# A two-layer perceiver on one core: the norm, routing and count steps around the second self-attention are put at other places in the issue order

**Profiler page.** How to read it: one execution, slowest core, us unless ns; L and a number is a source line. 1 busy time by engine, 2 the same in 40 slices (tenths; PEclk the granted TensorE clock), 3 DMA queues, 4 the chain that set the end, 5 groups by cost and what they waited for, 6 DMA issues and landing times. The chain is left out here.

```text
span 1857.1 us, 25717 instructions
## 1 busy us (share of the span) xinstructions
PE 1747.0 (94%) x9446; PEld 1433.3 (77%) x9446; DVE 1168.6 (63%) x2453; ACT 982.4 (53%) x2033; POOL 236.5 (13%) x138
## 2 busy tenths in 40 slices
PE   6999999998999889999999999999899879999996
PEld 4778888876878689999899989887455557778785
DVE  4777777764633427667677766998534446775753
ACT  4666767652243216556566656887332245665552
POOL 0000000000000012113121211222111012221221
PEclk8999999999999999999999999999999879999998
DMA  6222222206600399778687767667500337786721
GB/s 240 80 103 91 92 90 92 90 23 255 227 12 23 112 309 314 237 228 242 189 242 226 235 190 216 185 197 254 197 6 7 121 131 262 248 306 201 275 70 59
DMA packets 147131, 310.01 MB, mean 167 GB/s; under 512 B 11472, under 2 KB 100816, under 8 KB 135440
## 3 DMA queue, kind: packets, MB, share of 16 engines
q1 hardware_dynamic: 145072, 301.85, 49.8%
q0 software_dynamic: 1920, 6.36, 1.1%
HBM read 226.88 MB, written 81.28 MB: 166 GB/s over the span
## 5 line engine op out<-in xcount | busy, mean ns | idle before, releaser
L1120 ACT CAST PTH<-bank 128x512 fp32r<-128x512 f32 x256 | 149.8, 585 | 165.3 <-PE bank L1115 165.3
L1122 DVE TENSOR_TENSOR PTL<-bank,PTH 128x512 fp32r<-128x512 f32 x256 | 175.9, 687 | 95.0 <-ACT PTH L1120 94.1
L1641 DVE TENSOR_TENSOR WS<-EW,WS 128x1024 fp32r<-128x1024 f32 (+1 forms) x120 | 148.3, 1242 | 81.2 <-ACT WS L1638 79.3
L1100 ACT ACTIVATE TT<-TT,MX 128x512 f32<-128x512 f32 x256 | 186.6, 729 | 8.6 <-DVE MX L1090 8.6
L1072 DVE CUSTOM_DVE_ANT_0 TT<-bank,MASK 128x512 f32<-128x512 f32 x256 | 174.0, 681 | 5.9 <-POOL MASK L1053 5.3
L1638 ACT CAST WS<-EW 128x1024 fp32r<-128x1024 f32 (+1 forms) x144 | 139.2, 977 | 61.4 <-PE bank L1658 60.5
L1115 PE MATMUL bank<-IDN,TT 128*128 128x128 f32 x1024 | 155.2, 274 | 3.9 <-DVE RS L1165 2.8
L101 PE MATMUL bank<-BCH,WKT 128*128 128x256 f32 x512 | 149.6, 292 | 5.5 <-DVE BCL L629 4.8
L102 PE MATMUL bank<-BCL,WKT 128*128 128x256 f32 x512 | 146.0, 285 | 0.0
L103 PE MATMUL bank<-BCH,WKT 128*128 128x256 f32 x512 | 146.0, 285 | 0.0
L1141 PE MATMUL bank<-PTH,VG 128*128 128x256 f32 x512 | 142.7, 300 | 0.2 <-DVE PTL L1122 0.2
(11 more groups left out here) (292 smaller groups left out, 4359.8 us busy)
## 6 DMA issues: line engine op xcount, KB each, us to landing
EW<-in_ewg SPq DMA_DIRECT2D x48, 1024.0 KB, 6.0
KST<-tmp_k SPq DMA_DIRECT2D x43, 768.0 KB, 5.5
tmp_k<-EKH SPq DMA_DIRECT2D x128, 256.0 KB, 2.8
EW<-in_ewg SPq DMA_DIRECT2D x24, 768.0 KB, 5.6
CT<-in_ctxT SPq DMA_DIRECT2D x32, 512.0 KB, 3.2
CN<-in_ctxN SPq DMA_DIRECT2D x32, 512.0 KB, 3.2
BCT<-in_ctxT SPq DMA_DIRECT2D x32, 512.0 KB, 3.5
tmp_k<-EKL SPq DMA_DIRECT2D x64, 256.0 KB, 2.9
```

Of the source, the lines that this page charges most:

```text
L1100: t_e[(n, kc)] = tick("act", act.activation(TT[:, sl, cs], TT[:, sl, cs], ACT.Exp, bias=MX[:, n % 4, 5:6], scale=SC1, accum_out=SUM[:, b % ...
L1120: t = tick("act", act.copy(PTH[:, q], bank[bk][:]))
L1122: t = free[bk] = tick("dve", dve.tensor_tensor(PTL[:, q], bank[bk][:], f(PTH[:, q]), ALU.subtract))
L1641: t_lo = tick(low, E[low].tensor_tensor(WS[:, s, 1, 0:n * w], src, f(WS[:, s, 0, 0:n * w]), ALU.subtract))
```

**Old kernel.**

| what | value |
|---|---|
| time of the profiled execution | 1858.68 us |
| its span | 1857.1 us |
| PE / DVE / ACT busy, whole span | 94% / 63% / 53% |
| from 1304 to 1507 us (self-attention and routing) | PE busy 176.52 of 203.00 us, DVE 87.51, ACT 60.67 |
| granted clock of TensorE, same stretch | 0.93 |
| 1310 to 1320 us | granted clock 0.66 |
| 1460 to 1480 us | PE busy 17.49 of 20 us, granted clock 0.83 |
| 1480 to 1500 us | PE busy 15.78 of 20 us, granted clock 0.74 |

**Computes.**

```python
x = x + _L1_xattn_ref(_layernorm(x), ctx_1024, ctx_1024, mask, Wq, Wk, Wv, Wo)
x = x + _L1_attn_ref(_layernorm(x), wq, wk, wv, wo)
x = x + _L1_ffn_ref(_layernorm(x), gate_w, w1, w2, w3)

# _L1_attn_ref
q = apply_rotary_emb(q, cos, sin); k = apply_rotary_emb(k, cos, sin)
scores = jnp.einsum('bhid,bhjd->bhij', q, k) * scale
probs = jax.nn.softmax(jnp.where(causal, scores, -jnp.inf), axis=-1)
out = jnp.einsum('bhij,bhjd->bhid', probs, v)
out = jnp.einsum('btd,od->bto', out.transpose(0, 2, 1, 3).reshape(b, t, -1), wo)

# _L1_ffn_ref
scores = jax.nn.softmax(x2d @ gate_w.T, axis=1)
top_scores, sel = jax.lax.top_k(scores, 2)
counts = jnp.bincount(sel.reshape(-1), length=8)
...
h = silu(xe @ w1[e]) * (xe @ w3[e]); out = out + h @ w2[e]
```

**Change tried.** The statistics of batches 0 to 2 are no longer issued ahead of the last output projection of the cross-attention, but each beside its rows; those of batch 3 come after the projection of Q and K of batch 0. In `attend` the two routing steps between the K transposes and the scores move behind the exponentials, so that each of the five steps comes one place later. A fill is added there for batch 3 and taken from the second fill after the maxima; batch 0 loses its second fill after the exponentials, and its sixth unit comes ahead of the output projection. The counts are made before the tokens are listed, and all four weight splits are issued before the first gathered tokens are scaled and transposed.

```diff
@@ -1254,7 +1254,6 @@
-        t_rate = [norm_rate(b) for b in range(3)]
         while waiting:
             project_out(300)
@@ -1455,10 +1454,7 @@
             tk, kr_free[s] = turn(lambda j: KT2[:, j:j + 4, :], lambda j: KR[:, s, 128 * j:128 * j + 128], 8,
                                   t_kr[b], t_sc, ["act", "dve"])
             if b > 0:
-                route_step()
-            if 0 < b < 3:
                 fill()
-            route_step()
             need("pe", *tq, *tk)
@@ -1483,17 +1479,15 @@
             fill()
             if b == 3:
-                fill()
                 for q in range(4, 10):
                     load_group(q, *yt_readers)
             need("act", t)
             for h in range(16):
                 t = tick("act", act.activation(T2[:, h, :], T2[:, h, :], ACT.Exp, bias=M2[:, 1, h:h + 1], scale=0.125,
                                                accum_out=M2[:, 2, h:h + 1]))
+            route_step()
             fill()
             route_step()
-            if b == 0:
-                fill()
             tp, t_avb = turn(lambda j: P2[:, j:j + 4, :], lambda j: T2[:, j, :], 16, t, None, ["act", "dve"])
@@ -1543,14 +1537,13 @@
-        t_n = [norm_rows(b, t_rate[b]) for b in range(2)] + [None] * 2
-        t_yt[0] = norm_turn(0, t_n[0], 6)
-        t_rate.append(norm_rate(3))
+        t_yt[0] = layernorm(0, 6)
+        t_n = [None] + [norm_rows(1, norm_rate(1))] + [None] * 2
         rest(project(0, 0))
         t_yt[1] = norm_turn(1, t_n[1], 7)
-        for b in range(2, 4):
-            t_n[b] = norm_rows(b, t_rate[b])
+        t_n[2] = norm_rows(2, norm_rate(2))
         rest(project(0, 1))
+        t_n[3] = norm_rows(3, norm_rate(3))
         t_yt[2] = norm_turn(2, t_n[2], 6)
         t_yt[3] = norm_turn(3, t_n[3], 7)
@@ -1590,6 +1583,15 @@
         t_z = tick("pool", pool.memset(YO[1][:], 0.0))
+        need("pe", *t_ind, free[1], t_c)
+        for i in range(4):
+            m = pe.matmul(bank[1][:, 0:8], ONES[:], IND[:, i, :], start=(i == 0), stop=(i == 3))
+        t_n = tick("pe", m)
+        need("dve", t_n)
+        t = tick("dve", dve.tensor_reduce(CNF[:, 0:1], bank[1][0:1, 0:8], AX.X, ALU.max))
+        need("dve", t)
+        tick("dve", dve.tensor_copy(CNT[:, 8:9], CNF[:, 0:1]))
+        t_cnt = free[1] = tick("dve", dve.tensor_copy(CNT[:, 0:8], bank[1][0:1, 0:8]))
@@ -1807,27 +1809,16 @@
         pick(0, 0)
         list_tokens(0, 5)
         pick(0, 1)
-        need("pe", *t_ind, free[1], t_c)
-        ...
-        t_cnt = free[1] = tick("dve", dve.tensor_copy(CNT[:, 0:8], bank[1][0:1, 0:8]))
         list_tokens(1, 6)
-        for i in range(2):
-            split_half(i)
         for eng in ("dve", "pe", "act"):
             load_count(eng, 0)
+        for i in range(NR):
+            split_half(i)
         gather_act(0, 0)
         when("act", 0, lambda: gather_act(0, 1), ("act1",))
         turn_pe(0, 5, "pe")
         turn_act(0, 5)
         turn_dve(0, 5)
-        for i in range(2, NR):
-            split_half(i)
```

**Estimate beforehand.** TensorE in its fixed order was taken as the bound, idle only when waiting for VectorE or ScalarE. Terms of +2, +1.3, +2.4, +4.2, +1.2 and +1.8 sum to +12.9 us; less 2, 1869.5 us, range 1860 to 1877.

**Outcome.** Slower: a run takes 1.1% more time than it did.

The changed kernel took 1877.9 us (median; 1876.48 to 1882.47) against 1858.43 us before: ratio 1.0111, 95% interval 1.0088 to 1.0134, which is 19.5 us by the medians and 20.6 us by the ratio. It is slower, as forecast, but by more: the time lies 8.4 us above the 1869.5 us that was forecast and 0.9 us beyond the upper end of the range.

The account below looks back on a forecast made before the run.

Parts of the forecast that it names:

- The chain behind the exponentials costs 2.4 us in each of batches 1 to 3: Attention: table load, square root, reciprocal, scaling and hand-overs come between last exponential and P transposes, about 2.4 us.
- Batches 1 and 2 lose 1.3 and 2.4 us: Attention: late square root delays the P transposes; batch 1 gives back about 1 us ahead of its scores: +1.3, +2.4.
- Batch 3 loses 4.2 us, as the clock falls further: Attention, batch 3: added fill gains little, exponentials cover less work, clock falls, position matmuls wait for the choice chain: +4.2.
- Batch 0 loses 1.2 us: Attention, batch 0: two fills leave a wait where three fills of 3.5 us stood: +1.2 us.
- The norms at the start: about 1 us saved on the first wait, about 3 us lost on batch 3's, net 2: Start: one statistic instead of three saves about 1 us; batch 3's norm behind rotary work adds about 3: net +2.
- The experts start 1.8 us later, and four splits fit into the wait for the gather: Experts: count matmuls, 1.85 us, now precede listing and first gather: +1.8 us; reordered splits fit into the gather wait.
- Off 2 us for the clock and for slack: Whole kernel: 2 us taken off the sum, since a shorter wait may keep the clock up at the start, and for slack.
- The strongest way to the other side: TensorE does not wait for ScalarE's square root, fills cover more, clock stays up at the start: 1855 us; faster 0.10.

**Why the direction was right and the size too small.**

**The main cause.** Moving two routing steps behind the 16 exponentials makes TensorE wait for ScalarE, and the move is, by the best estimates, half to two thirds of the loss. With only these steps moved in the kernel before, it took 1868.1 us against 1855.2 us, 12.9 us beside the 19.5 us by which the whole change was slower; with only the routing and filling of `attend` put back in the changed kernel, it took 1865.8 us instead of 1877.9 us, and the ratio to the kernel before fell from 1.0111 to 1.0053 (by their two intervals, uncertain by about 0.003). ScalarE takes its work in order: the square root's input was ready at 1390.02 us in batch 1, but its table load began at 1393.79 us, when the last exponential was done. The load took 1.28 us; square root, reciprocal and scaling followed until 1396.07 us, and the P transposes stood behind the router's transposes in TensorE's order. With the square root alone issued ahead of the scores, the P transposes of batch 1 began 0.14 us after the last exponential instead of 4.66 us after it, and the ratio fell from 1.0111 to 1.0068 (95% interval to 1.0093, so the 8.0 us between the two are uncertain by several; the medians differ by 4.6 us).

A page of the Trainium skill bears on this: Perfetto Trace Analysis, section Tensor Engine Instruction, says that ScalarE and VectorE work through their queues strictly first in, first out. The trace agrees: the square root ran behind all 16 exponentials although its input had been ready for 5.1 us when it began (1390.02 to 1395.09).

**Step by step:**

- *The chain behind the exponentials costs 2.4 us in each of batches 1 to 3.* Right in kind and in size for the chain itself. From the last exponential to the router's transposes the changed trace has 2.4 us in batches 2 and 3, as was summed from table load, square root, reciprocal and scaling.
- *Batches 1 and 2 lose 1.3 and 2.4 us.* This is the step that failed. The forecast priced nothing but that chain between the exponentials and the product with V; from one batch's scores to the next's they lost 7.0 and 4.6 us. (The 1.3 us had 1 us taken off for a wait ahead of batch 1's scores; that wait of 0.87 us did go, and it counts in the 0.6 us of batch 0 below.) Three terms were left out. In batch 1 the router's transposes write a PSUM bank that the fill just issued also uses, so they waited for its rotary work on VectorE as well: 3.8 us behind the last exponential instead of 2.4 us. With the transposes in another bank their wait fell from 5.75 to 4.40 us. Second, the gate matmuls, 0.79 us, used to run while ScalarE still worked on exponentials and now stand between the P transposes and the product with V. Third, TensorE ran at a lower granted clock behind the longer wait: the four transposes took 1.09 us where they had taken 0.63 us ahead of the scores, and the P transposes 3.61 us instead of 2.53 us. Over batch 1's scores to output projection the granted clock was 1.00 before and 0.90 after. In the two traces the 7.0 us of batch 1 add up so: the P transposes began 4.5 us later (4.66 us behind the last exponential instead of 0.14 us, with the chain, the bank and the router's transposes between), 2.6 us more passed from there to the product with V (0.8 us of gate matmuls and 1.8 us of slower matmuls), 0.2 us were added behind it, and 0.4 us were saved ahead of the next scores.
- *Batch 3 loses 4.2 us, as the clock falls further.* In the changed kernel's profiled execution it lost only 1.4 us from scores to output projection (25.74 to 27.17 us), with 0.4 us gained ahead of them: the granted clock was 0.82 there after 0.77, and the V product took 3.77 us instead of 4.88 us. But that execution was a lucky one. In three more kernels with the same instructions in this stretch, but for one bank number, it took 28.56, 31.25 and 31.26 us at 0.75, 0.65 and 0.64, so 4.2 us lies inside what was measured, and in three of the four the clock was below the 0.77 of before. The position matmuls, which were to wait for the choice chain, waited 0.27 us. Of the wait of 7.83 us behind the fills, 5.10 us stayed when the square root was issued ahead of the scores: TensorE has one fill less there than before, when it waited 1.25 us for the exponentials.
- *Batch 0 loses 1.2 us.* 0.6 us up to the scores of batch 1, which include what batch 1 gains ahead of its scores; from batch 0's scores to its output projection it was 2.2 us, with a new wait of 2.08 us for the exponentials where the third fill had stood. The wait is the one that was forecast, and the size is small either way.
- *The norms at the start: about 1 us saved on the first wait, about 3 us lost on batch 3's, net 2.* The new wait was sized right (3.03 us), and with batch 3's norm issued ahead of the projection again 3.5 us came back. The saving was not there: the first wait grew from 4.26 to 4.38 us. The add of batch 3 did come sooner, 1.2 us after the start of the last projection matmuls instead of 3.1 us, but the statistics issued early had also pulled the table load of 1.28 us under that projection; issued late, it ran from 1308.68 us, in the open. That is read from the two traces and was not tried alone. The net was 3.5 us.
- *The experts start 1.8 us later, and four splits fit into the wait for the gather.* Measured 3.2 us. The splits did not fit: ScalarE's four casts did, but their subtractions on VectorE held back the tokens' second half. With two of the four splits put behind it, 1.0 us came back. The other 2.2 us are the counts' by the traces, beside the 1.8 us of the forecast; no run had the counts alone put back.
- *Off 2 us for the clock and for slack.* Wrong in sign. No stretch gave anything back, and the stretch up to batch 0's scores had a granted clock of 0.85 after 0.89 before. Without this deduction the forecast would have been 1871.5 us and still 6 us short. Batches 1 and 2 are 7.9 us short in the traces and the two ends 2.9 us; that batch 3 took little in the execution profiled makes up for part of it, and that is luck.

The strongest way to the other side, that fills would hide the late square root while the clock stayed up, is refuted: the fills had ended 5.75 us before the router's transposes began in batch 1, 4.40 us in batch 2 and 7.83 us in batch 3.

**What stays open.** From the last projection of the cross-attention to the first expert matmul the two traces differ by 20.4 us, and the profiled executions differ by 0.6 us more ahead of that and by 2.2 us more in the experts. There the kernels differ only in the first microseconds, and the granted clock was 0.97 before and 0.96 after. Whether the change lowers the clock in that stage or these two executions just drew it was not settled. Nor was it settled how the loss in `attend` divides between the square root's place, the place of the router's matmuls in TensorE's order and the clock. Here the clock did not hang on long waits alone: with the square root ahead of the scores, TensorE had waited no longer than 1.45 us in batch 1 and then still ran 15.04 us without a pause at a granted clock of 0.77, where the same work had taken 11.49 us at 1.00.

**What to carry to other kernels.**

Ask of a moved instruction what stands ahead of it on each engine that it crosses, not only on the bottleneck: a square root of 0.2 us behind 6.3 us of exponentials, with its own table load, became the gate for TensorE. Then list what the next engine still has to do in order behind it, and which buffers these share; a helper that picks its PSUM bank by parity can meet the one just filled. An early statistic may be worth its place because it brings a table load forward, and work that "fits under a DMA wait" has to fit on every engine that it uses, not on the first one alone.

**What the runs showed of the hardware.**

The table load of the square root cost 1.28 us and nothing beside it: in batch 1 the square root began 0.02 us after the load ended, and the load 0.02 us after the last exponential's read. The Trainium skill (ScalarE: Activation LUTs, section What ACT_TABLE_LOAD costs) gives about 1283 ns for the load, with which this agrees, and about 1380 ns of drain beside it, of which this trace shows nothing; had it been there, each of batches 1 to 3 would have lost about 1.4 us more, an estimate from that page's figure.

The same instructions of batch 3, from scores to output projection, took 27.17 to 31.26 us in four kernels, in step with the granted clock. The lines give us, busy times by engine (TensorE, its weight loads, VectorE, ScalarE, GpSimd), and then the clock; the kernels are the changed one, then the changed one with two of the four weight splits behind the first tokens, with batch 3's norm ahead of the second projection, and with the router's transposes in another PSUM bank:

```profile
1477.73:1504.90 27.17, 17.61 (x115) 14.16 (x115) 11.50 (x56) 13.10 (x42) 0.00 (x0) 0.82 0.54 213
```

```profile
1477.20:1505.76 28.56, 19.27 (x115) 15.83 (x115) 11.50 (x56) 12.77 (x42) 0.00 (x0) 0.75 0.51 203
```

```profile
1467.95:1499.21 31.26, 22.04 (x115) 18.67 (x115) 11.57 (x56) 12.77 (x42) 0.00 (x0) 0.64 0.47 185
```

```profile
1477.36:1508.61 31.25, 22.04 (x116) 18.67 (x115) 11.55 (x56) 12.77 (x42) 0.00 (x0) 0.65 0.47 185
```

VectorE's and ScalarE's busy times hardly move; TensorE's go from 17.61 to 22.04 us. In all four TensorE had been idle for 7.83 us ahead of the router's transposes. How much of the stretch it then ran at the lower of its two levels, 1.2 and 2.4 GHz, differed from run to run, as means from 0.82 to 0.64 show, and the stretch with it by 4.1 us. The spread is not new: with `attend` as it was before, two kernels took 25.74 and 23.75 us here. So a gain of 1 or 2 us has to be read from the stretch that it touches.
